# An attention and mixture-of-experts block on one core: new order and new PSUM banks for the attention tiles, with the probabilities-times-values block and the scatters split

## The chip, the cores and the metric

One of the eight cores of a Trainium2 chip runs the whole program. The metric is device time in microseconds (us): the median of three runs of the kernel before is 969.92 us (968.76 to 970.57). Lower is better.

## The reference

x is (4, 1024, 256): four batches of 1024 tokens of width 256. The context has 77 rows per batch. Cut to what is computed:

```python
q = layernorm(x) @ Wq.T + bq              # 16 heads of width 16
k, v = ctx @ Wk.T + bk, ctx @ Wv.T + bv
scores = where(mask == 0, -1e9, q @ k.T / 4)
x1 = x + (softmax(scores) @ v) @ Wo.T + bo
xf = layernorm(x1)
s = sigmoid(xf @ gate_weight.T)           # 32 experts in 8 groups of 4
# keep the 4 best groups (by s + bias), in them the 6 best experts; weights 2.5 * s / sum
routed = sum over the 6 experts e of weight_e * (silu(xf @ g_e.T) * (xf @ u_e.T)) @ dn_e.T
out = x1 + routed + shared expert of width 256
```

## The kernel before, in words

The 4096 tokens are 32 tiles of 128 tokens. The program has four stages: loads and set-up; the **attention loop** over the 32 tiles, which ends with each token's normalised row scattered into six experts' regions of a DRAM buffer `rows`; the **expert loop** over 224 blocks of 128 sorted rows, which adds its results into DRAM accumulators; and the shared expert with the final sum. The change touches the attention loop alone.

Every engine has its own hand-written order for that loop. `over_tiles(step)` (L301) counts n from -LEAD to NT + LAG - 1, and `at_tile(tile, lag, stage)` runs a stage for tile n - lag. So a step of one engine works on up to seven different tiles, and only semaphores tie the engines together. `need(eng, name, t)` waits until tile t's `name` is done; `freed` and `read_out` wait until a buffer or a PSUM bank has been read. Each engine works strictly down its own list.

The stages of one tile t, in the order in which its data passes through them:

- ScalarE `norm1` (L479) makes the normalised input; TensorE `tr_x` (L597) transposes it (2 transposes); ScalarE `ev_xT` (L484) copies it out; TensorE `q_proj` (L604), ScalarE `ev_q` (L489).
- TensorE `qk` (L613) first lays the mask down (4 matmuls, L617), then adds the scores (16, L621). They fill the four banks of `sc_ps`, which are single: the next tile's `qk` waits until this tile's are read.
- VectorE `row_max(0)`, `shift(0)`, then in its next step `row_max(1)`, `shift(1)` (L878 to L894): the row maxima and the subtraction, half of the heads each. `shift(1)` signals `score_sub`.
- ScalarE `exps` (L497) makes all 1232 exponentials of a row; TensorE `tr_p(0)`, `tr_p(1)`, `tr_p(2)` (L626) transpose them in 4, 4 and 2 chunks; ScalarE `ev_pT` (L502) copies the chunks out.
- TensorE `pv` (L641), the probabilities-times-values block: 10 chunks, 20 matmuls of 51 columns in one piece. VectorE `inverse_sums` and `normalise` (L898, L902); TensorE `tr_o` (L651), ScalarE `ev_oT` (L511), TensorE `o_proj` (L658), VectorE `residual` (L908).
- VectorE `x1_stats`, `x1_mean_var`, `x1_var_eps`; GpSimd `inverse_std` (L439) raises the variance to -0.5; VectorE `norm2` (L931); TensorE `tr_x2` (L665), ScalarE `ev_x2T` (L516), TensorE `gate` (L672), ScalarE `gate_exp` (L522).
- VectorE, fourteen small stages from `gate_add` to `row_weights` (L940 to L1003), each on 32 columns or fewer, find the six experts; TensorE `rank` (L679, 3 bf16 matmuls) counts how many earlier tokens each expert has; VectorE `place_chosen`, `place_index` (which writes `dest`) and `count_on` (L1006 to L1012).
- GpSimd `scatter` (L430) waits for `dest` and issues six indirect DMAs of one tile, each with 128 rows.

TensorE's step before (L687) is: `gate`(n-4), `qk`(n), `tr_x`(n+1), `tr_o`(n-2), `tr_p(0)`(n-1), `tr_p(1)`(n-1), `q_proj`(n+1), `o_proj`(n-2), `tr_x2`(n-3), `pv`(n-1), `rank`(n-4), `tr_p(2)`(n). ScalarE's has `exps` and, right behind it, `ev_q`; `rank` uses the bank that `ev_q` reads (`read_out(pe, "qT", t, 5)`).

After the loop each engine writes a block of zero rows behind the end of each expert's region (`store_tails`, L291), GpSimd only when all its scatters are issued. SyncE then waits for all scatters and all tails before it loads the first block of rows for the experts (L379 to L390).

Of the kernel before, what the change touches and what calls it, by code (L numbers as in the profile page):

```python
# [36 lines left out]
def chunk_head(c):  # L37

    return min(P * c // C, H - 3)
# [50 lines left out]
def build(nc, x, mask, wq, wk, wv, wo, bqk, bvo, ctx_t, gate_w, gate_b, egu, edn, sgu, sdn, const_in, ids_in, out):  # L90
# [6 lines left out]
    with ExitStack() as ctx:  # L97
# [119 lines left out]

        xT_ps = bank[1][:, 0:D].rearrange("p (k n) -> p k n", k=KT)
        q_ps = bank[1][:, 0:D]
        pT_ps = [bank[3], bank[2], bank[0]]  # L220
        pv_ps = bank[3][:, 0:H * PV]
        oT_ps = bank[0][:, 0:D]
        y_ps = bank[0][:, 0:D]
        x2T_ps = bank[2][:, 0:D].rearrange("p (k n) -> p k n", k=KT)
        lg_ps = bank[2][:, 0:E]
        rk_ps = bank[1][:, 0:E]
        ps8 = [sc_ps[:, i, :] for i in range(4)] + [b[:, :] for b in bank]
# [70 lines left out]

        LEAD, LAG = 1, 6

# [116 lines left out]
        def _(pool):  # L417
# [11 lines left out]

            def scatter(t, m, s):  # L430
                need(pool, "dest", t)
                need(pool, "xn2", t)
                need(pool, "row_w", t)
                need(pool, "row_id", t)
                for k in range(TOPK):
                    pool.indirect_dma_start(rows[:, :], bass.IndirectOffsetOnAxis(ap=dest[:, m % 2, k:k + 1], axis=0),  # L436
                                            rowb[:, m, :], None).then_inc(scat[m], 16)

# [6 lines left out]
            def step(tile):  # L445
                at_tile(tile, 3, scatter)
                at_tile(tile, 0, inverse_std)
            over_tiles(step)

# [17 lines left out]
        def _(a):  # L467
# [34 lines left out]
            def ev_pT(f):  # L502
                def stage(t, m, s):
                    need(a, f"pT_ps{f}", t)
                    if f == 2:
                        freed(a, "pv", t, 1)
                    n = min(4, NCH - 4 * f)
                    a.activation(pTf[:, 4 * f * P:(4 * f + n) * P], pT_ps[f][:, 0:n * P], ACT.Copy).then_inc(S_[f"pT{f}"], 1)  # L508
                return stage
# [16 lines left out]

            def step(tile):
                at_tile(tile, 2, ev_pT(1))
                at_tile(tile, 1, exps)
                at_tile(tile, 0, ev_q)  # L530
                at_tile(tile, 4, ev_x2T)
                at_tile(tile, -1, norm1)
                at_tile(tile, 1, ev_pT(2))
                at_tile(tile, 4, gate_exp)
                at_tile(tile, -1, ev_xT)
                at_tile(tile, 2, ev_oT)
                at_tile(tile, 1, ev_pT(0))
            over_tiles(step)
# [28 lines left out]
        def _(pe):  # L567
# [29 lines left out]
            def tr_x(t, m, s):  # L597
                need(pe, "xn", t)
                read_out(pe, "place", t, -6)
                for k in range(KT):  # L600
                    last = nc.tensor.transpose(xT_ps[:, k, :], xn[:, m % 2, k * P:(k + 1) * P], ident)
                last.then_inc(S_["xT_ps"], 1)

            def q_proj(t, m, s):  # L604
                need(pe, "xnT", t)
                read_out(pe, "xnT", t, 0)
# [19 lines left out]
            def tr_p(f):  # L626
                def stage(t, m, s):
                    if f == 0:
                        read_out(pe, "o", t, -1)
                    if f == 1:  # L630
                        read_out(pe, "gate_exp", t, -3)
                    if f == 2:
                        need(pe, "probs", t)
                        read_out(pe, "x1", t, -2)
                    for c in range(4 * f, min(4 * f + 4, NCH)):
                        last = nc.tensor.transpose(pT_ps[f][:, (c % 4) * P:(c % 4 + 1) * P],  # L636
                                                   probs[:, m % 2, c * P:(c + 1) * P], ident)
                    last.then_inc(S_[f"pT_ps{f}"], 1)
                return stage

            def pv(t, m, s):  # L641
                read_out(pe, "pT0", t, 0)
                for f in range(3):
                    need(pe, f"pT{f}", t)
                for c in range(NCH):
                    n0 = chunk_head(c) * PV
                    last = mm(pv_ps[:, n0:n0 + 3 * PV], pT[:, c, :], vbd[:, m, c, :, :].rearrange("p a b -> p (a b)"),  # L647
                              start=c == 0, stop=c == NCH - 1, skip_group_check=True)
                last.then_inc(S_["pv"], 1)

            def tr_o(t, m, s):  # L651
                need(pe, "o", t)
                read_out(pe, "pT2", t, 1)
                for k in range(KT):
                    last = nc.tensor.transpose(oT_ps[:, k * P:(k + 1) * P], o[:, m % 2, k * P:(k + 1) * P], ident)
                last.then_inc(S_["oT_ps"], 1)

            def o_proj(t, m, s):  # L658
                need(pe, "oT", t)
                read_out(pe, "oT", t, 0)  # L660
                for k in range(KT):
                    mm(y_ps, oT[:, m % 2, k * P:(k + 1) * P], wo_sb[:, k, :], start=k == 0, stop=False)
                mm(y_ps, onesb[0:3, :], bo3[:, :], start=False, stop=True).then_inc(S_["y_ps"], 1)

            def tr_x2(t, m, s):  # L665
                need(pe, "xn2", t)
                read_out(pe, "pT1", t, 2)
# [11 lines left out]
            def rank(t, m, s):  # L679
                need(pe, "sel", t)  # L680
                need(pe, "selcum", t)
                read_out(pe, "qT", t, 5)
                mm(rk_ps, trib[:, :], sel[:, m % 2, :], start=True, stop=False)
# [3 lines left out]
            def step(tile):  # L687
                at_tile(tile, 4, gate)
                at_tile(tile, 0, qk)
                at_tile(tile, -1, tr_x)  # L690
                at_tile(tile, 2, tr_o)
                at_tile(tile, 1, tr_p(0))
                at_tile(tile, 1, tr_p(1))
                at_tile(tile, -1, q_proj)
                at_tile(tile, 2, o_proj)
                at_tile(tile, 3, tr_x2)
                at_tile(tile, 1, pv)
                at_tile(tile, 4, rank)
                at_tile(tile, 0, tr_p(2))
            over_tiles(step)  # L700


# [93 lines left out]
        def _(v):  # L796
# [101 lines left out]
            def inverse_sums(t, m, s):  # L898
                need(v, "pv", t)
                v.reciprocal(rsum[:, :], pvv[:, :, DH]).then_inc(S_["o_rcp"], 1)  # L900
# [119 lines left out]
            def step(tile):  # L1020
                at_tile(tile, 5, expert_take)
                at_tile(tile, 6, count_on)
                at_tile(tile, 1, row_max(1))
                at_tile(tile, 1, shift(1))
                at_tile(tile, 5, expert_select)
                at_tile(tile, 3, residual)
                at_tile(tile, 3, x1_stats)
                at_tile(tile, 5, chosen_scores)
# [3 lines left out]
                at_tile(tile, 5, place_chosen)  # L1032
                at_tile(tile, 2, inverse_sums)
                at_tile(tile, 2, normalise)
                at_tile(tile, 3, x1_mean_var)
                at_tile(tile, 4, row_ids)
                at_tile(tile, 4, gate_add)
                at_tile(tile, 3, x1_var_eps)
                at_tile(tile, 5, place_index)
                at_tile(tile, 4, sigmoid)  # L1040
                at_tile(tile, 3, norm2)
                at_tile(tile, 4, corrected)
                at_tile(tile, 0, row_max(0))
                at_tile(tile, 4, group_max)
                at_tile(tile, 0, shift(0))
                at_tile(tile, 4, group_top)
                at_tile(tile, 4, group_take)
                at_tile(tile, 4, mask_groups)
                at_tile(tile, 4, expert_top)
            over_tiles(step)  # L1050


# [135 lines left out]
```

## Time and profile before

| what | us |
|---|---|
| median of 3 runs | 969.92 |
| the profiled execution, its device time | 965.83 |
| span of its trace, first to last instruction | 964.2 |
| TensorE busy, share of the span | 843.5 (87%) |
| VectorE busy | 512.8 (53%) |
| GpSimd busy | 567.3 (59%) |
| ScalarE busy | 279.3 (29%) |
| mean granted TensorE clock | 0.883 of 2.4 GHz |

In the profile PE is TensorE's matmuls and PEld its weight loads, DVE is VectorE, ACT ScalarE, POOL GpSimd and SP SyncE. A row of the timeline merges a run of like instructions. Matmuls overlap, so the cost of a group is read from its start to the start of the next group, not from its duration. The granted clock is 1.00 at 2.4 GHz and 0.50 at 1.2 GHz.

### The profile page before, as it was taken

To read this page: it belongs to the slowest core of one execution; us is meant where nothing else is said; L and a number is where in the kernel's file an instruction comes from. 1 tells how busy PE (TensorE), PEld (TensorE's weight loads), DVE (VectorE), ACT (ScalarE), POOL (GpSimd) and SP (SyncE) were. 2 spreads that over 40 slices of the span, in tenths; PEclk is the share of its full clock that TensorE was granted. 3 is DMA by queue.
4 is the path that set the end of the run, shared out by engine and by line. 5 is a ranking of instruction groups with operands and counts; after the bars stand their busy time and mean duration, and the time that the engine had idled before them with its cause. 6 is when DMAs were issued, how large, how long until landed. Compare 5 with 4: busy or idle time off the path is not lost.

```text
span 964.2 us, 16500 instructions
## 1 busy us (share of the span) xinstructions
PE 843.5 (87%) x4963; PEld 687.4 (71%) x4963; DVE 512.8 (53%) x1629; ACT 279.3 (29%) x595; POOL 567.3 (59%) x470
## 2 busy tenths in 40 slices
PE   4998999999999999404989899999998999878996
PEld 3886888888888888303868777777777877754554
DVE  3502678787778878640444444444444444442656
ACT  0002654545455544102322222222222222210110
POOL 0200056666666766770788888888888888882000
PEclk9555987898888878656999999999999999998999
DMA  9699623333333333385789999999999999978786
GB/s 285 205 368 353 217 96 121 128 114 121 119 128 109 129 118 121 138 222 159 110 152 150 154 148 151 151 154 150 151 153 151 151 153 152 151 102 205 227 261 210
DMA packets 144101, 160.03 MB, mean 166 GB/s; under 512 B 17665, under 2 KB 137093, under 8 KB 144018
## 3 DMA queue, kind: packets, MB, share of 16 engines
q0 software_dynamic: 41952, 59.28, 35.3%
q1 hardware_dynamic: 98824, 96.99, 35.0%
q10 hardware_dynamic: 3242, 2.73, 1.1%
q8 instruction: 43, 0.70, 0.3%
q14 instruction: 40, 0.33, 0.1%
HBM read 70.61 MB, written 84.15 MB: 161 GB/s over the span
## 4 chain that ended last, share of the span: by engine, by line
DMA 28%; POOL 25%; issue 21%; PE 18%; DVE 4%; SPq 2%; ACT 0%; DVEq 0%; POOLq 0%
DMA acc<-work 25%; POOL rows L436 18%; POOL acc L457 7%; PE sc_ps L775 6%; PE sc_ps L585 4%; DVE work L1121 2%; PE sc_ps L586 2%; PE bank L786 2%; DMA rows<-padrow 1%; PE sc_ps L734 1%; SPq L294 1%; DVE wgu L1142 1%; DMA wdn<-in_ctx_t 1%; POOL rstd L442 1%; PE bank L647 0%
## 5 line engine op out<-in xcount | busy, mean ns | idle before, releaser
L457 POOL DMA_INDIRECT acc<-work x224 | 347.8, 1553 | 96.7 <-DVE work L1121 59.5
L1121 DVE TENSOR_SCALAR work<-bank,work 128x256 f32<-128x256 f32 x224 | 108.1, 483 | 225.7 <-DMA acc<-work 222.8
L734 PE MATMUL sc_ps<-wgu,work 128*128 x896 | 215.7, 384 | 11.0 <-ACT work L544 10.4
L436 POOL DMA_INDIRECT rows<-work,dest x192 | 189.2, 985 | 56.9 <-issue 55.6
L734 PEld LDWEIGHTS sc_ps<-wgu,work 128*128 128x128 f32 x896 | 163.0, 192 | 32.1 <-issue 14.2
L544 ACT ACTIVATE work<-sc_ps 128x512 f32<-128x512 f32 x112 | 66.9, 597 | 197.7 <-PE sc_ps L719 197.7
L751 PE MATMUL bank<-wdn,work 128*128 x448 | 116.8, 383 | 2.3 <-DVE work L1105 2.3
L719 PE MATMUL sc_ps<-cst,work 128*128 128x128 f32 x448 | 81.4, 284 | 41.9 <-DMA work<-rows 40.6
L719 PEld LDWEIGHTS sc_ps<-cst,work 128*128 128x128 f32 x448 | 55.2, 142 | 68.2 <-DMA work<-rows 34.3
L442 POOL TENSOR_TENSOR rstd<-var,cst 128x1 f32<-128x1 f32 x32 | 18.1, 564 | 126.9 <-DVE var L929 126.9
L549 ACT ACTIVATE work<-sc_ps 128x256 f32<-128x256 f32 x112 | 43.0, 384 | 143.7 <-PE sc_ps L734 143.7
L751 PEld LDWEIGHTS bank<-wdn,work 128*128 128x128 f32 x448 | 77.0, 192 | 9.2 <-issue 3.3
L647 PE MATMUL bank<-vbd,work 128*128 128x51 f32 x640 | 74.8, 272 | 0.0
L647 PEld LDWEIGHTS bank<-vbd,work 128*128 128x128 f32 x640 | 74.0, 192 | 0.3 <-issue 0.2
L1099 DVE TENSOR_TENSOR work<-work,sc_ps 128x256 f32<-128x256 f32 x112 | 46.1, 411 | 38.0 <-ACT work L549 37.1
L775 PE MATMUL sc_ps<-store,wsgu 128*128 128x512 f32 x128 | 57.9, 608 | 5.7 <-DVE work L1121 5.7
L881 DVE TENSOR_REDUCE mx<-sc_ps 128x8 f32<-128x616 f32 x64 | 50.8, 794 | 21.5 <-PE sc_ps L621 21.5
L636 PE MATMUL bank<-cst,work 128*128 128x128 f32 x320 | 58.3, 325 | 1.5 <-ACT work L499 1.4
L499 ACT ACTIVATE work<-work 128x1232 f32<-128x1232 f32 x32 | 39.4, 1230 | 59.3 <-DVE work L889 59.3
L508 ACT ACTIVATE work<-bank 128x512 f32<-128x512 f32 (+1 forms) x96 | 48.1, 525 | 21.7 <-PE bank L636 21.2
L889 DVE TENSOR_TENSOR work<-sc_ps,mx 128x616 f32<-128x616 f32 x64 | 51.2, 799 | 1.2
L775 PEld LDWEIGHTS sc_ps<-store,wsgu 128*128 128x128 f32 x128 | 24.9, 196 | 35.0 <-issue 34.7
(141 smaller groups left out, 1127.8 us busy)
## 6 DMA issues: line engine op xcount, KB each, us to landing
work<-rows SPq DMA_DIRECT2D x224, 144.5 KB, 3.6
wgu<-acc SPq DMA_DIRECT2D x32, 512.0 KB, 6.3
acc<-padrow SPq DMA_DIRECT2D x3, 4224.0 KB, 28.3
wgu<-in_egu SPq DMA_DIRECT2D x4, 2048.0 KB, 16.3
store<-in_x SPq DMA_DIRECT2D x8, 512.0 KB, 8.9
wdn<-in_edn SPq DMA_DIRECT2D x4, 1024.0 KB, 11.3
acc<-work SPq DMA_DIRECT2D x32, 128.0 KB, 1.9
store<-work SPq DMA_DIRECT2D x32, 128.0 KB, 2.0
```

Of the source, the lines that this page charges most:

```text
L436: pool.indirect_dma_start(rows[:, :], bass.IndirectOffsetOnAxis(ap=dest[:, m % 2, k:k + 1], axis=0), rowb[:, m, :], None).then_inc(scat[m] ...
L457: pool.indirect_dma_start(acc[m % R_ACC][:, :], bass.IndirectOffsetOnAxis(ap=xe[:, m, ROW - 1:ROW].bitcast(u32), axis=0), ye[:, m % R_ACC, ...
L544: a.activation(xeT[:, m % 2, :], ps8[m % 2], ACT.Copy).then_inc(S_["xeT"], 1)
L636: last = nc.tensor.transpose(pT_ps[f][:, (c % 4) * P:(c % 4 + 1) * P], probs[:, m % 2, c * P:(c + 1) * P], ident)
L647: last = mm(pv_ps[:, n0:n0 + 3 * PV], pT[:, c, :], vbd[:, m, c, :, :].rearrange("p a b -> p (a b)"), start=c == 0, stop=c == NCH - 1, skip ...
L719: last = nc.tensor.transpose(ps8[m % 2][:, (2 * w + k) * P:(2 * w + k + 1) * P], xe[:, 2 * m + w, k * P:(k + 1) * P], ident)
L734: last = mm(ps8[2 + m % 2][:, w * 2 * I:(w + 1) * 2 * I], xeT[:, m % 2, (2 * w + k) * P:(2 * w + k + 1) * P], wgu[:, bass.ds(e * 512 + k * ...
L751: last = mm(ps8[6 + m % 2][:, w * D:(w + 1) * D], hidT[:, m % 2, w * I:(w + 1) * I], wdn[:, bass.ds(e * D, D)], start=True, stop=True)
L775: last = mm(ps8[2 * h + g].rearrange("p (b n) -> p b n", b=B), wsgu[:, k, g * SI + h * P:g * SI + (h + 1) * P], xs[:, k, :, :], start=k == ...
L881: red(mx4[:, 2 * half:2 * half + 2, :], four(half), AX.X, ALU.max).then_inc(S_[f"score_max{half}"], 1)
L889: last = tt(probs[:, m % 2, 0:HC].rearrange("p (r h c) -> p r h c", r=4, h=4)[:, 2 * half:2 * half + 2], four(half), mx4[:, 2 * half:2 * h ...
L1121: ts(ye[:, r, :], ps8[6 + m % 2][:, w * D:(w + 1) * D], xe[:, 2 * m + w, bass.ds(e + D, 1)], None, ALU.mult).then_inc(S_["ye"], 1)
```

## The change

It does five things. `pv` becomes three stages of 8, 8 and 4 matmuls, each placed elsewhere in the step. The stages of TensorE, ScalarE and VectorE stand in a new order with partly other lags. The PSUM banks of the small results are dealt anew, and the `read_out` waits follow them. GpSimd's six scatters of a tile are issued three before and three behind `inverse_std`. `LEAD` is 2 in place of 1.

```diff
-        xT_ps = bank[1][:, 0:D].rearrange("p (k n) -> p k n", k=KT)
+        xT_ps = bank[0][:, 0:D].rearrange("p (k n) -> p k n", k=KT)
         q_ps = bank[1][:, 0:D]
-        pT_ps = [bank[3], bank[2], bank[0]]
-        pv_ps = bank[3][:, 0:H * PV]
-        oT_ps = bank[0][:, 0:D]
-        y_ps = bank[0][:, 0:D]
-        x2T_ps = bank[2][:, 0:D].rearrange("p (k n) -> p k n", k=KT)
-        lg_ps = bank[2][:, 0:E]
-        rk_ps = bank[1][:, 0:E]
+        pT_ps = [bank[3], bank[3], bank[1]]
+        pv_ps = bank[2][:, 0:H * PV]
+        oT_ps = bank[2][:, 0:D]
+        y_ps = bank[3][:, 0:D]
+        x2T_ps = bank[1][:, 0:D].rearrange("p (k n) -> p k n", k=KT)
+        lg_ps = bank[1][:, 0:E]
+        rk_ps = bank[0][:, 0:E]
...
-        LEAD, LAG = 1, 6
+        LEAD, LAG = 2, 6
...
-            def scatter(t, m, s):
-                need(pool, "dest", t)
...
+            def scatter(half):
+                def stage(t, m, s):
+                    if half == 0:
+                        need(pool, "dest", t)
...
+                    for k in range(half * TOPK // 2, (half + 1) * TOPK // 2):
...
-                at_tile(tile, 3, scatter)
+                at_tile(tile, 3, scatter(0))
                 at_tile(tile, 0, inverse_std)
+                at_tile(tile, 3, scatter(1))
...
+                at_tile(tile, 5, gate_exp)
+                at_tile(tile, -1, norm1)
+                at_tile(tile, 0, ev_xT)
+                at_tile(tile, 2, ev_pT(0))
+                at_tile(tile, 2, ev_pT(2))
+                at_tile(tile, 3, ev_oT)
                 at_tile(tile, 2, ev_pT(1))
+                at_tile(tile, 0, ev_q)
                 at_tile(tile, 1, exps)
-                at_tile(tile, 0, ev_q)
                 at_tile(tile, 4, ev_x2T)
-                at_tile(tile, -1, norm1)
-                at_tile(tile, 1, ev_pT(2))
-                at_tile(tile, 4, gate_exp)
-                at_tile(tile, -1, ev_xT)
-                at_tile(tile, 2, ev_oT)
-                at_tile(tile, 1, ev_pT(0))
...
-            def pv(t, m, s):
-                read_out(pe, "pT0", t, 0)
-                for f in range(3):
+            def pv(f):
+                def stage(t, m, s):
                     need(pe, f"pT{f}", t)
...
+                    if f == 0:
+                        read_out(pe, "oT", t, -1)
+                    for c in range(4 * f, min(4 * f + 4, NCH)):
...
             def rank(t, m, s):
                 need(pe, "sel", t)
                 need(pe, "selcum", t)
-                read_out(pe, "qT", t, 5)
+                read_out(pe, "xnT", t, 6)
...
             def step(tile):
-                at_tile(tile, 4, gate)
+                at_tile(tile, 2, pv(2))
+                at_tile(tile, 1, tr_p(0))
+                at_tile(tile, 1, tr_p(2))
                 at_tile(tile, 0, qk)
-                at_tile(tile, -1, tr_x)
+                at_tile(tile, 5, rank)
                 at_tile(tile, 2, tr_o)
-                at_tile(tile, 1, tr_p(0))
                 at_tile(tile, 1, tr_p(1))
                 at_tile(tile, -1, q_proj)
+                at_tile(tile, 1, pv(0))
                 at_tile(tile, 2, o_proj)
                 at_tile(tile, 3, tr_x2)
-                at_tile(tile, 1, pv)
-                at_tile(tile, 4, rank)
-                at_tile(tile, 0, tr_p(2))
+                at_tile(tile, 1, pv(1))
+                at_tile(tile, -2, tr_x)
+                at_tile(tile, 3, gate)
```

VectorE's new step, as the changed file has it: `mask_groups`(n-5), `place_index`(n-6), `row_max(1)`, `shift(1)`(n-1), `residual`(n-3), `expert_top`, `expert_take`, `chosen_scores`(n-5), `x1_stats`, `x1_mean_var`, `x1_var_eps`(n-3), `inverse_sums`(n-2), `gate_add`(n-4), `expert_select`, `row_ids`(n-5), `sigmoid`(n-4), `sum_guard`(n-5), `corrected`(n-4), `normalise`(n-2), `group_max`(n-4), `count_on`(n-6), `row_max(0)`(n), `sum_inverse`(n-5), `group_top`(n-4), `shift(0)`(n), `norm2`(n-3), `group_take`(n-4), `place_chosen`, `row_weights`(n-5). Before, the six stages between `shift(0)` and `row_max(1)` were `group_top`, `group_take`, `mask_groups`, `expert_top`, `expert_take` and `count_on`.

## Rows read from the trace of the kernel before

**Rows 1.** The page, part 4: shares of the chain by line
```profile
DMA acc<-work 25%; POOL rows L436 18%; POOL acc L457 7%; PE sc_ps L775 6%; PE sc_ps L585 4%; DVE work L1121 2%; PE sc_ps L586 2%; PE bank L786 2%; DMA rows<-padrow 1%; PE sc_ps L734 1%; SPq L294 1%; DVE wgu L1142 1%; DMA wdn<-in_ctx_t 1%; POOL rstd L442 1%; PE bank L647 0%
```

**Rows 2.** Timeline of POOL, 370 to 440 us: start, duration, engine, line, operands
```profile
378.06 1.12 POOL L436 DMA_INDIRECT rows<-work,dest  x1 [0.24 <-issue]
...
394.37 0.57 POOL L442 TENSOR_TENSOR rstd<-var,cst 128x1 f32<-128x1 f32 x1
...
402.62 0.58 POOL L442 TENSOR_TENSOR rstd<-var,cst 128x1 f32<-128x1 f32 x1
...
425.93 5.43 POOL L295 DMA_DIRECT2D rows<-padrow  x10
```

**Rows 3.** Timeline of PE, 219 to 240 us; in brackets the idle before
```profile
219.88 0.18 PE L683 MATMUL bank<-sel,trib 128*128 128x32 bf16 x1 [0.66 <-ACT work L493]
...
224.56 1.91 PE L636 MATMUL bank<-cst,work 128*128 128x128 f32 x8
...
228.77 2.33 PE L647 MATMUL bank<-vbd,work 128*128 128x51 f32 x20
230.94 0.18 PE L683 MATMUL bank<-sel,trib 128*128 128x32 bf16 x1
...
231.02 0.42 PE L636 MATMUL bank<-cst,work 128*128 128x128 f32 x2
231.27 0.53 PE L676 MATMUL bank<-wg_sb,work 128*128 128x32 f32 x4
231.64 0.69 PE L617 MATMUL sc_ps<-repb,maskb 77*128 77x308 bf16 x4
...
232.99 0.44 PE L601 MATMUL bank<-cst,work 128*128 128x128 f32 x2
...
233.49 1.04 PE L636 MATMUL bank<-cst,work 128*128 128x128 f32 x8
234.36 1.06 PE L609 MATMUL bank<-work,wq_sb 128*128 128x128 f32 x8
...
236.70 2.33 PE L647 MATMUL bank<-vbd,work 128*128 128x51 f32 x20
239.70 0.18 PE L683 MATMUL bank<-sel,trib 128*128 128x32 bf16 x1 [0.67 <-ACT work L493]
```

**Rows 4.** Who waited for whom, 100 to 400 us: us in total, times, longest
```profile
PE bank L683 <- ACT work L493: 9.2, 14, 0.7
```

**Rows 5.** Busy time by stretch; columns PE, PEld, DVE, ACT, POOL, granted clock, DMA, GB/s
```profile
220.00:226.00 6.00, 6.00 (x40) 4.98 (x39) 4.19 (x18) 2.19 (x7) 4.03 (x5) 0.50 0.33 117
227.00:239.00 12.00, 12.00 (x108) 10.41 (x106) 9.89 (x41) 6.11 (x14) 7.74 (x9) 1.00 0.33 118
```

**Rows 6.** Timeline of PE, the instruction behind the last score matmul of tiles 5 and 31
```profile
126.94 0.69 PE L601 MATMUL bank<-cst,work 128*128 128x128 f32 x2
...
378.73 0.69 PE L655 MATMUL bank<-cst,work 128*128 128x128 f32 x2
```

**Rows 7.** Timeline of DVE, the same tile
```profile
233.00 0.41 DVE L934 TENSOR_SCALAR work<-work,mv,rstd 128x256 f32<-128x256 f32 x1 [0.30 <-POOL rstd L442]
233.33 0.18 DVE L950 TENSOR_TENSOR sfc<-score,gbias 128x32 f32<-128x32 f32 x1
233.43 0.79 DVE L881 TENSOR_REDUCE mx<-sc_ps 128x8 f32<-128x616 f32 x1
...
234.25 0.80 DVE L889 TENSOR_TENSOR work<-sc_ps,mx 128x616 f32<-128x616 f32 x1
...
236.15 0.79 DVE L881 TENSOR_REDUCE mx<-sc_ps 128x8 f32<-128x616 f32 x1
```

**Rows 8.** Timeline of ACT, the same tile
```profile
237.81 1.23 ACT L499 ACTIVATE work<-work 128x1232 f32<-128x1232 f32 x1 [2.60 <-DVE work L889]
238.94 0.61 ACT L493 ACTIVATE work<-bank,bias_qk 128x128 f32<-128x128 f32 x2
239.45 0.38 ACT L520 ACTIVATE work<-bank 128x256 f32<-128x256 f32 x1
```

More of the change, by code:

```diff
@@ L428, in _ @@
             pool.tensor_tensor(rstd1[:, :], tmp1[:, 0, :], const("half_neg"), ALU.pow).then_inc(S_["rstd1_ready"], 1)
-            def scatter(t, m, s):
-                need(pool, "dest", t)
[L432 to L437, printed above, removed]
+            def scatter(half):
+                def stage(t, m, s):
+                    if half == 0:
+                        need(pool, "dest", t)
+                        need(pool, "xn2", t)
+                        need(pool, "row_w", t)
+                        need(pool, "row_id", t)
+                    for k in range(half * TOPK // 2, (half + 1) * TOPK // 2):
+                        pool.indirect_dma_start(rows[:, :],
+                                                bass.IndirectOffsetOnAxis(ap=dest[:, m % 2, k:k + 1], axis=0),
+                                                rowb[:, m, :], None).then_inc(scat[m], 16)
+                return stage
             def inverse_std(t, m, s):
@@ L504, in stage @@
                     need(a, f"pT_ps{f}", t)
-                    if f == 2:
-                        freed(a, "pv", t, 1)
+                    if t >= 1:
+                        a.wait_ge(S_["pv"], 3 * (t - 1) + f + 1)
                     n = min(4, NCH - 4 * f)
@@ L598, in tr_x @@
                 need(pe, "xn", t)
-                read_out(pe, "place", t, -6)
+                read_out(pe, "place", t, -7)
                 for k in range(KT):
@@ L605, in q_proj @@
                 need(pe, "xnT", t)
-                read_out(pe, "xnT", t, 0)
+                read_out(pe, "pT2", t, -2)
                 for h in range(2):
@@ L628, in stage @@
                     if f == 0:
[L629 to L632, printed above, removed]
                         need(pe, "probs", t)
                         read_out(pe, "x1", t, -2)
+                    if f == 1:
+                        read_out(pe, "pT0", t, 0)
+                    if f == 2:
+                        read_out(pe, "gate_exp", t, -3)
                     for c in range(4 * f, min(4 * f + 4, NCH)):
@@ L639, in tr_p @@
                 return stage
-            def pv(t, m, s):
-                read_out(pe, "pT0", t, 0)
-                for f in range(3):
+            def pv(f):
+                def stage(t, m, s):
                     need(pe, f"pT{f}", t)
[L645 to L649, printed above, removed]
+                    if f == 0:
+                        read_out(pe, "oT", t, -1)
+                    for c in range(4 * f, min(4 * f + 4, NCH)):
+                        n0 = chunk_head(c) * PV
+                        last = mm(pv_ps[:, n0:n0 + 3 * PV], pT[:, c, :], vbd[:, m, c, :, :].rearrange("p a b -> p (a b)"),
+                                  start=c == 0, stop=c == NCH - 1, skip_group_check=True)
+                    last.then_inc(S_["pv"], 1)
+                return stage
             def tr_o(t, m, s):
                 need(pe, "o", t)
-                read_out(pe, "pT2", t, 1)
+                read_out(pe, "o", t, 0)
                 for k in range(KT):
@@ L659, in o_proj @@
                 need(pe, "oT", t)
-                read_out(pe, "oT", t, 0)
+                read_out(pe, "pT1", t, 1)
                 for k in range(KT):
@@ L666, in tr_x2 @@
                 need(pe, "xn2", t)
-                read_out(pe, "pT1", t, 2)
+                read_out(pe, "qT", t, 4)
                 for k in range(KT):
@@ L898, in inverse_sums @@
             def inverse_sums(t, m, s):
-                need(v, "pv", t)
+                need(v, "pv", t, 3)
                 v.reciprocal(rsum[:, :], pvv[:, :, DH]).then_inc(S_["o_rcp"], 1)
@@ L1020, in step @@
             def step(tile):
-                at_tile(tile, 5, expert_take)
-                at_tile(tile, 6, count_on)
+                at_tile(tile, 5, mask_groups)
+                at_tile(tile, 6, place_index)
                 at_tile(tile, 1, row_max(1))
                 at_tile(tile, 1, shift(1))
+                at_tile(tile, 3, residual)
+                at_tile(tile, 5, expert_top)
+                at_tile(tile, 5, expert_take)
+                at_tile(tile, 5, chosen_scores)
+                at_tile(tile, 3, x1_stats)
@@ L1025, in step @@
+                at_tile(tile, 3, x1_mean_var)
+                at_tile(tile, 3, x1_var_eps)
+                at_tile(tile, 2, inverse_sums)
+                at_tile(tile, 4, gate_add)
                 at_tile(tile, 5, expert_select)
-                at_tile(tile, 3, residual)
-                at_tile(tile, 3, x1_stats)
-                at_tile(tile, 5, chosen_scores)
+                at_tile(tile, 5, row_ids)
+                at_tile(tile, 4, sigmoid)
                 at_tile(tile, 5, sum_guard)
-                at_tile(tile, 5, sum_inverse)
@@ L1031, in step @@
-                at_tile(tile, 5, row_weights)
[L1032 to L1049, printed above, removed]
+                at_tile(tile, 4, corrected)
+                at_tile(tile, 2, normalise)
+                at_tile(tile, 4, group_max)
+                at_tile(tile, 6, count_on)
+                at_tile(tile, 0, row_max(0))
@@ L1050, in _ @@
+                at_tile(tile, 5, sum_inverse)
+                at_tile(tile, 4, group_top)
+                at_tile(tile, 0, shift(0))
+                at_tile(tile, 3, norm2)
+                at_tile(tile, 4, group_take)
+                at_tile(tile, 5, place_chosen)
+                at_tile(tile, 5, row_weights)
             over_tiles(step)
```

## The prediction

> **What bounds the kernel now.** I read the chain that ended last first. By line its largest parts are the expert loop's accumulating DMAs (25%) and then POOL's scatters of the attention loop, L436, with 18% [rows 1]. The expert loop is untouched and begins when the last scatter and the tails have landed, so the change is worth what it moves the end of POOL's scatters, 425.93 us in this trace [rows 2]. The POOL timeline shows that those scatters run without a wait only at the end. From one `inverse_std` to the next with nothing to wait for, a tile takes POOL 402.62 - 394.37 = 8.25 us [rows 2]. In the steady loop a tile takes (378.73 - 126.94) / 26 = 9.68 us, counted from behind the scores of tile 5 to behind those of tile 31 [rows 6]. So POOL is starved there, by VectorE's `dest`, which TensorE's pace sets.
>
> TensorE's timeline shows why its pace is 9.68. Tiles come in pairs: 219.88 to 230.94 is 11.06 us, 230.94 to 239.70 is 8.76 [rows 3]. The second has an idle of 0.67 us at its end: `rank` waits for `ev_q`, which stands behind `exps`. This comes 14 times and makes 9.2 us [rows 4]. Without it the second tile is 8.09 us of work. The first tile is longer by 2.97 us, and the stretches say what that is: granted clock 0.50 (1.2 GHz) from 220 to 226 us, right behind the idle, and 1.00 (2.4 GHz) from 227 to 239 [rows 5]. Before this fall TensorE did the 20 matmuls of `pv`, 51 columns each, and then nothing for 0.66 us; behind the `pv` of 228.77, with no idle, the clock stayed [rows 3, 5]. So two things cost: a short idle, and the clock that falls with it. The fall is the larger.
>
> **The change part by part.** TensorE does the same work: 8.09 us a tile at 2.4 GHz, whatever the order. I cost the split of `pv` at nothing (its matmuls are 2.17 / 20 = 0.11 us apart either way, 228.77 to 230.94 [rows 3]; two more places to wait, at 0 to 0.1 us each). What can change is the idle and the clock.
>
> The old loop of waits (scores, softmax, `ev_q`, `rank`, `tr_p(2)`, `gate`, scores) goes: `rank` now waits for `ev_xT`, long done. But the new order closes another. `gate`(n-3) stands last in TensorE's step and needs `ev_x2T`(n-3), which ScalarE does right behind `exps`(n), whose scores were made in this same step. From the scores to `gate` the other engines need:
>
> - 0.15 for the scores to reach VectorE (an estimate; at most the 0.44 from 232.99 to 233.43 [rows 3, 7]);
> - `row_max(0)` to `shift(0)` 0.82, with one more small stage in between 0.10 (233.33 to 233.43), `shift(0)` 0.80, `norm2` 0.33, then `group_take` (two instructions), `place_chosen`, `row_weights`, `mask_groups`, `place_index`, six at 0.10, and from `row_max(1)` to `exps` 237.81 - 236.15 = 1.66: together 4.31 [rows 7, 8];
> - `exps` 1.13 to the next start, an evacuation 0.38 [rows 8], and 0.15 until TensorE starts again (the copies end at 239.55, `rank` starts at 239.70 [rows 3, 8]).
>
> That is 6.12 us. Meanwhile TensorE has the old work from 232.99 to 236.70, 3.71, plus `pv` 2.17, less four transposes of eight (0.87 / 2 = 0.44) and the last fifth of `pv` (0.43), plus `rank` 0.08: 5.09 us [rows 3]. **The new idle is 1.03 us in every tile at full clock**, larger than the 0.67 of every other tile. Behind `gate` (0.37) come `pv(2)` 0.43, `tr_p(0)` 0.44, `tr_p(2)` 0.25 and the scores 1.35: 2.84. A tile takes 6.12 + 2.84 = **8.96 us at full clock**. Its bounds are 8.75 (if the small stages hide behind each other) and 9.15.
>
> **Whether the clock still falls** decides more. The new stretch in front of the scores holds `tr_x2`, 8 matmuls of `pv`, two transposes, 1.03 us of nothing, `gate` with 32 columns, 4 of `pv`, six transposes. The old one held 20 of `pv`, 0.67 of nothing, `rank`, two transposes, `gate`. There is less `pv` and more transposing, but also more idle, and it comes in each tile. I take the falls to go on, in 0.4 of the tiles against 14 in 27 before (between 0.25 and 0.6). Each costs 2.97 us of TensorE's work [rows 3]. If it fell wholly beside the idle it would net 2.97 - 1.03 = 1.94; the part that hits the scores is inside the loop and hides nowhere, so up to 2.97. I take 2.0, nearer the low end as the nearest row pair (19.82 for two tiles against 2 x 8.76, a net 2.3) has a smaller idle to hide in. The pace is 8.96 + 0.4 x 2.0 = 9.76 us; its range is 9.45 to 10.1.
>
> **The scatters in two parts** free `inverse_std` from three of six issues. `norm2` waited 0.30 us for it [rows 7]; in the new order `norm2` stands behind `row_max(0)` and `shift(0)` as well (1.6 us more), and POOL has 9.76 - 8.25 = 1.5 us to spare a tile, so this is hidden and worth 0. Its cover goes if the pace comes near 8.25.
>
> **Start.** TensorE's first steps have the same latencies; `tr_p(0)` (0.44, or twice that at half clock) now stands in front of the scores of tile 1, and `rank` starts one step later. I put the scores of tile 5 0.3 us later (0 to 3).
>
> **End.** `dest` now comes one step later. `place_index`(26) is done 0.15 + 4.31 - 1.66 = 2.8 us behind the scores of tile 31, so scatter 26 starts at about +3.1; before, it started at 378.06, 0.67 ahead of that point [rows 2, 6]. That is +3.8. From there POOL needed 47.87 us; without waits it needs 3 x 8.25 + (425.93 - 402.62 - 0.76) = 47.3 [rows 2]. So the end is 3.2 us later. SyncE's stores hang on `x1` and `xn2T` and are not on this path; the tails and all behind them move with POOL.
>
> **Sum:** 26 x (9.76 - 9.68) + 0.3 + 3.2 = +5.6 us on the profiled execution's 965.83, so 971.4. That execution is 4.1 us under the median of the runs shown; on the median's scale it is 969.92 + 5.6 = 975.5.
>
> **Rivals.** *The clock holds* (the faster side). If the spread-out `pv` and the transposes beside it outweigh the idle, the pace is 8.96 and the loop saves 26 x 0.72 = 18.7, less 3.5: 954.7. For it: tiles without the idle kept the clock [rows 3, 5]; it decides from the point where a fall comes in fewer than about one tile in five. Against it: every one of the 14 idles had a fall behind it, and the new idle is longer.
> The Trainium skill (TensorE: Matmul & The Clock Gate, section Why this matters for your kernels) warns only of idle gaps several times as long as these; by that rule neither the old nor the new idle would lower the clock, which gives this rival's time. The trace disagrees: 0.66 us was enough.
>
> *POOL bounds.* If VectorE's chain is some 0.8 us shorter than I make it and the clock holds, the idle all but goes, and POOL's 8.25 to 8.4 sets the pace: 26 x 1.3 less 2 is about -32, so 938. Against it: the four passes over the scores and `exps` alone are 0.82 + 0.80 + 1.66 + 1.13 = 4.4.
>
> *The clock falls in most tiles.* At 0.6 falls of 2.5 us the pace is 10.46 and the time 969.92 + 20.3 + 3.5 = 993.7. For it: the idle comes in each tile, so each tile can fall.
> The Trainium skill (same page, Part 4) says that transposes do not count as activity; by that the new stretch is the emptier one and this rival the likelier. The trace speaks against it: behind two and then eight transposes at half clock (224.56) it had risen by 227 [rows 3, 5].
>
> **How the numbers follow.** Falls go on (forecast) 0.58, its own range 967 to 983; clock holds 0.27; POOL bounds 0.06; most tiles fall 0.09. A measurement can tell about 0.2%, 1.9 us. Of the forecast case about 0.05 lies below -1.9 and 0.10 within. So faster 0.27 + 0.06 + 0.05 = 0.38, same 0.10, slower 0.52. The range takes in the clock-holds case with its shorter chain (953) and ends at 985, since little of the last rival lies lower.
>
> **What would show it.** The waits should list `gate` (the new line of its matmul) behind ScalarE's L520 copy about 27 times with near 1 us at full clock, and `rank` behind nothing. Steps between the scores should be 8.96 where the clock is 1.00 throughout, and the stretches should still show 0.50 behind a good part of those idles. POOL should wait for `dest` in each tile. A clock of 1.00 from 130 to 380 us would prove the first rival, and an idle under 0.3 us my chain wrong.

## The result, and the profile after

The changed kernel takes **983.07 us** (median of 4 runs, 978.39 to 986.85) against 969.34 for the kernel before (4 runs); the ratio is 1.0146, with a 95% interval of 1.0093 to 1.0200. It is slower, by 13.7 us between the medians. The profiled execution took 986.85 us, the slowest of its four, with a span of 985.2; against the profiled execution of before that is +21.0, so shares of the difference below are shares of 21, and only some two thirds of them are seen between the medians.

The waits of the changed kernel from 100 to 400 us (us in total, times, longest) have the new wait where the prediction put it; line 683 is `gate`'s matmul, line 525 ScalarE's `ev_x2T`. The wait of [rows 4] is gone.

```profile
POOL rows L438 <- DVE dest L1026: 66.4, 26, 5.8
PEld bank L683 <- ACT work L525: 20.0, 23, 1.1
PE bank L683 <- ACT work L525: 15.2, 22, 0.9
```

A tile at full clock, on TensorE's timeline (start, duration, line; in brackets the idle before), from behind the scores of tile 5 to `gate` and the parts after it. It answers to [rows 3]:

```profile
129.41 0.19 PE L690 MATMUL bank<-sel,trib 128*128 128x32 bf16 x1
...
133.42 0.99 PE L653 MATMUL bank<-vbd,work 128*128 128x51 f32 x8
134.25 0.40 PE L606 MATMUL bank<-cst,work 128*128 128x128 f32 x2
135.31 0.60 PE L683 MATMUL bank<-wg_sb,work 128*128 128x32 f32 x4 [0.66 <-ACT work L525]
135.75 0.63 PE L653 MATMUL bank<-vbd,work 128*128 128x51 f32 x4
136.21 0.83 PE L641 MATMUL bank<-cst,work 128*128 128x128 f32 x6
```

The other side of the wait, on VectorE's and ScalarE's timelines; these answer to [rows 7, 8]:

```profile
129.55 0.80 DVE L890 TENSOR_REDUCE mx<-sc_ps 128x8 f32<-128x616 f32 x1 [0.62 <-PE sc_ps L626]
...
130.40 0.78 DVE L898 TENSOR_TENSOR work<-sc_ps,mx 128x616 f32<-128x616 f32 x1
131.10 0.41 DVE L943 TENSOR_SCALAR work<-work,mv,rstd 128x256 f32<-128x256 f32 x1
...
132.01 0.78 DVE L890 TENSOR_REDUCE mx<-sc_ps 128x8 f32<-128x616 f32 x1
```

```profile
133.66 1.23 ACT L504 ACTIVATE work<-work 128x1232 f32<-128x1232 f32 x1 [1.75 <-DVE work L898]
134.80 0.37 ACT L525 ACTIVATE work<-bank 128x256 f32<-128x256 f32 x1
```

Read them as one chain: scores out at 129.41, `row_max(0)` at 129.55, `row_max(1)` at 132.01, `exps` at 133.66, `ev_x2T` from 134.80 to 135.17, `gate` at 135.31. That is 5.90 us, while TensorE had work for 5.08 (up to about 134.49). The gap between starts is 0.82 us; the profile lists 0.66 of it as idle, since the modelled end of the last transpose takes up the rest.

A later tile, in which the clock falls right behind that idle: the six transposes take 1.11 us to the next start in place of 0.67, mask and scores 2.50 in place of 1.36.

```profile
236.31 0.60 PE L683 MATMUL bank<-wg_sb,work 128*128 128x32 f32 x4 [0.77 <-ACT work L525]
236.75 0.63 PE L653 MATMUL bank<-vbd,work 128*128 128x51 f32 x4
237.21 1.32 PE L641 MATMUL bank<-cst,work 128*128 128x128 f32 x6
238.32 1.23 PE L622 MATMUL sc_ps<-repb,maskb 77*128 77x308 bf16 x4
239.48 1.41 PE L626 MATMUL sc_ps<-kbd,work 32*128 32x154 f32 x16
```

Busy time by stretch, columns as in [rows 5] (the granted clock is the third number from the end): ahead of that idle, in the slow stretch, and over the whole loop.

```profile
227.00:235.30 8.30, 8.30 (x82) 7.30 (x81) 7.10 (x33) 4.04 (x10) 5.71 (x7) 1.00 0.37 123
237.50:240.50 3.00, 3.00 (x25) 2.23 (x23) 1.40 (x10) 1.27 (x4) 2.35 (x3) 0.50 0.35 127
130.00:395.00 265.00, 250.35 (x1969) 209.56 (x1967) 182.94 (x832) 127.33 (x283) 166.31 (x182) 0.84 0.32 113
```

The same stretch of the kernel before:

```profile
127.00:378.00 251.00, 242.38 (x1970) 209.74 (x1972) 199.39 (x831) 126.93 (x285) 167.97 (x182) 0.85 0.34 121
```

The clock's mean is nearly the same (0.84 and 0.85), but TensorE stands idle for 14.7 us in place of 8.6, and every microsecond of the longer loop is spent at that mean. Read in steps of 0.25 us from behind the scores of tile 5 to behind those of tile 31, the clock falls 20 times in these 26 tiles (13 before). The changed kernel has a listed idle in front of `gate` in 21 of them, 0.64 to 0.90 us long, and 20 of the 21 have a fall 0.3 to 1.2 us behind them; before, 13 tiles had the idle (0.65 to 0.67), and each of the 13 had a fall. The five tiles without an idle begin at half clock, where TensorE comes late by itself.

The end of the scatters, POOL's timeline, and the edge behind the scores of tile 31; they answer to [rows 2, 6]:

```profile
395.29 0.21 PE L690 MATMUL bank<-sel,trib 128*128 128x32 bf16 x1
```

```profile
398.64 0.96 POOL L438 DMA_INDIRECT rows<-work,dest  x1 [2.97 <-DVE dest L1026]
...
411.24 0.57 POOL L446 TENSOR_TENSOR rstd<-var,cst 128x1 f32<-128x1 f32 x1 [0.85 <-DVE var L938]
...
447.47 2.76 POOL L295 DMA_DIRECT2D rows<-padrow  x5
```

The last scatters are out 21.5 us later, and this lies in three places; what follows them is 0.5 us shorter. The scores of tile 5 are out 129.41 - 126.94 = 2.5 us later; this is there already at tile 0 (89.82 against 87.14), and the traces of the nine experiments made on the changed kernel, whose edits lie behind that point, have the scores of tile 0 anywhere from 86.5 to 88.2. So it is at least for the most part scatter and not the change. The 26 tiles take 265.88 us in place of 251.79, +14.1, a pace of 10.23 us. The end, from there to the last scatter, is 52.18 in place of 47.20, +5.0.

### The profile page after: what moved, and what is told of

It reads as the page before. It is cut to its first block, busy times and chain, and to the rows that moved or that the text cites. A ratio compares the mean times of both kernels' runs of the same rounds, so it can differ in the third digit from the quotient of the medians.

```text
span 985.2 us, 16526 instructions
## 1 busy us (share of the span) xinstructions
PE 857.8 (87%) x4963; PEld 693.1 (70%) x4963; DVE 493.1 (50%) x1629; ACT 280.9 (29%) x595; POOL 565.3 (57%) x470
## 4 chain that ended last, share of the span: by engine, by line
PE 35%; DMA 28%; issue 12%; DVE 12%; POOL 7%; SPq 2%; ACT 2%; DVEq 0%; ACTq 0%; POOLq 0%
DMA acc<-work 25%; POOL acc L462 6%; PE sc_ps L784 6%; PE sc_ps L590 4%; PE bank L641 4%; DVE work L898 4%; PE sc_ps L626 4%; PE bank L653 3%; PE sc_ps L622 3%; PE sc_ps L591 2%; DVE work L1130 2%; PE bank L795 2%; DVE mx L890 2%; PE bank L683 2%; PE bank L614 1%
## 5 line engine op out<-in xcount | busy, mean ns | idle before, releaser
L438 POOL DMA_INDIRECT rows<-work,dest x192 | 187.0, 974 | 114.4 <-DVE dest L1026 67.3
L653 PE MATMUL bank<-vbd,work 128*128 128x51 f32 x640 | 87.9, 278 | 0.0
L653 PEld LDWEIGHTS bank<-vbd,work 128*128 128x128 f32 x640 | 83.2, 200 | 0.4 <-issue 0.2
L1108 DVE TENSOR_TENSOR work<-work,sc_ps 128x256 f32<-128x256 f32 x112 | 46.0, 411 | 38.7 <-ACT work L554 38.7
L641 PE MATMUL bank<-cst,work 128*128 128x128 f32 x320 | 61.9, 340 | 2.2 <-ACT work L504 2.2
L641 PEld LDWEIGHTS bank<-cst,work 128*128 128x128 f32 x320 | 50.0, 183 | 2.9 <-ACT work L504 2.6
```

## The experiments

Theory A, to be tested: the loop scores, softmax, `exps`, `ev_x2T`, `gate` is longer than the work that covers it; the idle that this leaves also brings the clock down. Its rivals stand in the expectations. All times are medians, beside the kernel before on the same chip (968.7 to 969.3). The pace is read on each trace as in the prediction, over 26 tiles, and the clock is the mean over the same tiles.

| kernel | us | ratio to before (95%) | pace | clock |
|---|---|---|---|---|
| changed | 983.1 | 1.0146 (1.009 to 1.020) | 10.23 | 0.84 |
| e1: `ev_x2T` first | 933.0 | 0.963 (0.961 to 0.965) | 8.13 | 1.00 |
| e2: dense filler | 950.4 | 0.980 (0.979 to 0.982) | 8.83 | 1.00 |
| e3: `pv` whole | 945.1 | 0.976 (0.973 to 0.978) | 8.51 | 0.99 |
| e4: before, `ev_q` first | 936.1 | 0.965 (0.963 to 0.967) | 8.45 | 0.98 |
| e5: thin filler | 960.7 | 0.992 (0.989 to 0.996) | 9.09 | 0.97 |
| e6: scatters whole | 991.7 | 1.023 (1.020 to 1.027) | 10.20 | 0.88 |
| e7: e1, scatters whole | 975.2 | 1.006 (1.004 to 1.008) | 9.62 | 0.90 |
| e8: `pv(2)` behind `pv(1)` | 940.1 | 0.970 (0.967 to 0.973) | 8.43 | 1.00 |
| e9: e1 and e8 | 932.2 | 0.963 (0.961 to 0.965) | 8.11 | 1.00 |
| e10b: one dense filler | 952.3 | 0.982 (0.979 to 0.984) | 8.90 | 0.99 |

**e1, the loop opened at ScalarE.**

```diff
                 at_tile(tile, 0, ev_q)
+                at_tile(tile, 4, ev_x2T)
                 at_tile(tile, 1, exps)
-                at_tile(tile, 4, ev_x2T)
```

> The changed kernel with ev_x2T ahead of exps in ScalarE's list, nothing else. Theory A (the loop scores - softmax - exps - ev_x2T - gate makes the idle, and the idle makes the clock fall): gate waits for nothing; the next wait is tr_p(0) for exps, 0.15 + 4.3 + 1.23 + 0.15 = 5.85 us behind the scores, when TensorE gets there at 5.08 + 0.37 + 0.43 = 5.9, so next to no idle, no or few falls, a pace of 8.3 to 8.6 us a tile (POOL's 8.25, TensorE's 8.1) against 10.23: about 983 - 45 = 938 us (932 to 948). Theory B (the thin stretch itself, with few columns a microsecond, lowers the clock, idle or not): falls go on in most tiles, pace 9.5 or more, 965 us or more.

Measured 933.0 us: 50 us under the changed kernel, 36 under the one before. `gate` waits for nothing; what is left is a wait of `tr_p(0)` for `exps`, in some tiles. TensorE's and POOL's timelines of e1:

```profile
257.12 0.53 PE L683 MATMUL bank<-wg_sb,work 128*128 128x32 f32 x4
257.48 0.63 PE L653 MATMUL bank<-vbd,work 128*128 128x51 f32 x4
258.31 0.87 PE L641 MATMUL bank<-cst,work 128*128 128x128 f32 x6 [0.20 <-ACT work L504]
```

```profile
253.79 0.57 POOL L446 TENSOR_TENSOR rstd<-var,cst 128x1 f32<-128x1 f32 x1
...
261.94 0.57 POOL L446 TENSOR_TENSOR rstd<-var,cst 128x1 f32<-128x1 f32 x1
```

POOL now issues scatter behind scatter, 8.15 us from one `inverse_std` to the next in this pair. Until about 210 us the tiles of e1 take 7.93 us, TensorE's own sum, and from then on 8.26 in the mean: POOL has fallen so far behind that VectorE's `norm2` waits for `inverse_std` in each tile (16 times, 8.5 us, from 210 to 343 us; not once from 125 to 210). Theory A holds, and B falls: the thin stretch is still there, and the clock is 1.00.

**e2, the wait left and filled.**

```diff
             def gate(t, m, s):
+                for i in range(3):
+                    mm(bank[2][:, 384:512], ident, ident, start=False, stop=False, skip_group_check=True)
                 need(pe, "xn2T", t)
```

> The changed kernel with three useless fp32 128x128 matmuls into an unused part of the bank of pv in front of gate's wait: the loop of waits stays as long as it is, but TensorE works through most of the 0.65 us. Theory A (idle lowers the clock, and the falls are the larger cost): pace at the loop's 8.83 us with the clock at 1.00, so 26 x (8.83 - 10.23) = -36: about 947 us. Theory C (only the wait's latency counts, the clock is a by-product): no change, 978 us or more. Theory B: also falls, 970 or more.

Measured 950.4 us, the pace 8.83 in all but one tile. The loop is exactly as long as it was at full clock in the changed kernel (129.41 to 138.24 there is 8.83 as well). Useless work gains 33 us, so that much of the changed kernel's time was the clock and not the wait; theory C falls. What the loop itself costs beside e1, whose pace is in part POOL's, is the 17 us from e2 to e1.

**e3 and e8, the parts of `pv`.** e3 puts all three where `pv(1)` stands; e8 moves only `pv(2)` there:

```diff
-                at_tile(tile, 2, pv(2))
...
                 at_tile(tile, 1, pv(1))
+                at_tile(tile, 1, pv(2))
```

> The changed kernel with its three parts of pv put back together where pv(1) stands. Theory A: TensorE's sum is the same, the idle in front of gate stays, the stretch before it is thinner: falls in as many tiles or more (0.73 to 1), pace 10.2 to 10.7, 983 to 996 us; at 2.4 GHz a tile is shorter by the 0.45 of pv(2) that leaves the loop, so a low end of 975. Theory D (the split keeps the clock up, that is its worth): 1005 us or more. Theory E (the split itself costs): below 972.

e3 missed: 945.1 us, where theory A as I had written it said 983 to 996, with a low end of 975. The number lies in the range of theory E, that the split itself costs. I had left out that moving `pv(2)` changes both sides of the same comparison, and had counted only the shorter loop. It takes 0.4 us out of the stretch from `gate` to the scores, which is inside the loop, and puts it into the work that covers the loop. e8 was made to tell that from the number of joints.

> The changed kernel with pv(2) directly behind pv(1) of the same tile; pv(0) stays apart, so the block is still spread in two. Theory I (what e3 took away is the 0.43 us of pv(2) between the end of exps and the scores: it lengthens the loop and shortens the work that covers it): the same as e3, 8.42 us a tile, no listed idle to speak of, clock holds, 943 to 948 us. Theory J (e3 gained by having pv in one piece, through fewer joints): 955 us or more.

Measured 940.1 us with `pv(0)` still apart. TensorE's timeline of e8:

```profile
254.42 1.44 PE L653 MATMUL bank<-vbd,work 128*128 128x51 f32 x12
255.69 0.40 PE L606 MATMUL bank<-cst,work 128*128 128x128 f32 x2
256.30 0.60 PE L683 MATMUL bank<-wg_sb,work 128*128 128x32 f32 x4 [0.21 <-ACT work L525]
256.74 0.89 PE L641 MATMUL bank<-cst,work 128*128 128x128 f32 x6
```

The idle is 0.21 us where it was 0.66, a tile takes 8.42, and the clock is 1.00. So theory I holds for the pace: e3 and e8 both have 8.41 to 8.42 in nearly every tile. Why e8's median is 5 us under e3's, below the range that I gave, was not tried; in the profiled runs the scores of tile 5 are out 2.0 us earlier in e8, e3's last tile before the edge has a fall, behind a listed idle of only 0.32 us, and behind the loop e8 needs 53.3 us to its last scatter where e3 needs 57.3, with waits of POOL for `dest` of up to 2.8 us. So theory E falls too: splitting the block was not what cost, and the place of its last fifth was worth 43 us, the falls that went with it included.

**e4, the same idea in the kernel before.**

```diff
-                at_tile(tile, 1, exps)
                 at_tile(tile, 0, ev_q)
+                at_tile(tile, 1, exps)
```

> The kernel BEFORE with ev_q ahead of exps in ScalarE's list, nothing else. Theory A: rank waits for nothing; tr_p(2) needs exps at 0.44 + 4.35 + 0.03 + 1.23 + 0.15 = 6.2 us behind the scores, when TensorE gets there at 5.96, so an idle of 0.2 at most; falls go, pace 8.3 to 8.6 against 9.68: 969 - 30 = 939 us (932 to 950). Theory F (the wait moves to tr_p(2) at nearly full length and the clock falls as before): 962 to 970 us.

Measured 936.1 us. Nothing of the change is needed for most of what e1 gains: two lines of the old ScalarE list, swapped, make `rank` wait for nothing, with `pv` in one piece, the scatters whole and `LEAD` at 1. One fall is left in the 26 tiles, behind an idle of 0.24 us at `tr_p(2)`. The new PSUM banks and `LEAD` 2 were not taken back by themselves in any run; with the loops opened on both sides, e1 and e4, all the rest of the change makes 3 us.

**e5 and e10b, what the clock answers to.** e5 fills the wait with four matmuls of 8 columns, e10b with one of e2's three.

```diff
+                for i in range(4):
+                    mm(bank[2][:, 384:392], ident, ident[:, 0:8], start=False, stop=False, skip_group_check=True)
```

> As e2_filler, but the filler is four fp32 matmuls of 8 columns each with a full 128x128 weight load: TensorE is occupied for about the same 0.7 us, yet streams next to nothing. Theory A1 (the clock falls when TensorE is unoccupied): clock holds as in e2, pace 8.83, 946 to 953 us. Theory A2 (the clock falls when few columns stream, and an idle is only the extreme of it): falls in about as many tiles as in the changed kernel (19 of 26), 972 to 988 us. I hold A2 for the likelier, as pv with its 51 columns was part of each thin stretch before.

> As e2_filler with one dense filler matmul in place of three: the loop stays at 8.83 us and a listed idle of about 0.43 us stays in front of gate. If the falls grow with the length of the idle: 0.21 us in each tile (e8) made none, 0.66 made falls in 19 of 26 tiles (changed kernel), so somewhere between, 953 to 972 us. If a fall needs no more than some idle: as the changed kernel, 978 or more. If only idles over 0.5 count: 946 to 953.

e5 lies between: 960.7 us over ten runs that scatter from 957 to 972. In its trace no idle is left in front of `gate` in the loop, yet the clock fell three times in the 26 tiles. A2, which I held for the likelier, is mostly wrong: with TensorE occupied the clock stayed up in 23 tiles. But A1 is not whole either, since e2, with the same loop and many columns, had no fall there and is 10 us faster. e10b keeps 0.43 us of idle in nearly every tile and still has a clock of 1.00 to tile 30, 952.3 us, beside e2's 950.4.

So the length of the idle matters: no idle of 0.20 to 0.44 us in e8 and e10b had a fall behind it, and 20 of 21 in the changed kernel did. But it does not decide alone. One tile of e10b has an idle of 0.66 us and keeps its clock, and tile 30 loses it behind one of 0.60; e3 and e4 each have one fall behind a shorter idle (0.32 and 0.24); e6, below, has idles of 1.5 us without a fall. What else decides stays open. The idle of e10b that cost nothing, and the granted clock over the loop of e10b, up to its one fall, and of e5:

```profile
284.17 0.60 PE L685 MATMUL bank<-wg_sb,work 128*128 128x32 f32 x4 [0.66 <-ACT work L525]
```

```profile
129.00:354.00 225.00, 214.08 (x1983) 184.55 (x1981) 179.45 (x819) 124.05 (x278) 161.86 (x177) 1.00 0.37 130
```

```profile
129.00:364.00 235.00, 234.87 (x2169) 207.41 (x2172) 181.98 (x831) 125.95 (x282) 164.90 (x180) 0.97 0.36 127
```

**e6 and e7, the scatters whole again**, in the changed kernel and in e1:

```diff
                 at_tile(tile, 3, scatter(0))
+                at_tile(tile, 3, scatter(1))
                 at_tile(tile, 0, inverse_std)
-                at_tile(tile, 3, scatter(1))
```

> The changed kernel with all six scatters in front of inverse_std, as before. norm2(t) then waits for six issues: from place_index to the next norm2 is 0.3 + 7.6 + 0.25 + 0.57 + 0.1 and from norm2 to place_index 0.75, a loop of 9.5 us. Theory G (that loop is hidden under 10.23): tiles in which the clock fell do not change, tiles at full clock go from 8.83 to at most 9.5, which adds at most 7 x 0.7 = 5 us: 978 to 990 us. Theory H (the split was what cost, POOL's three-and-three making dest late): below 976.

> e1_copy_first with all six scatters in front of inverse_std. The loop norm2 - place_index - six scatters - inverse_std - norm2 of 9.5 us is now the longest, against 7.9 to 8.3 in e1: pace 9.3 to 9.6, + 26 x 1.2 = +31, so 964 us, and more (to 975) if the wait on VectorE makes idles in front of tr_p(0) and the clock falls there. Rival (POOL's sum of work is the same, so the split is worth nothing): 930 to 938 us.

e6 is 991.7 us, 8.6 over the changed kernel and just outside what G gave; H falls. But it did not get there as G says. Its 26 tiles take 265.1 us, 0.8 less than the changed kernel's: many steps grow, to 9.68 us at full clock and to 12.3 with a fall, and the falls go from 20 to 7. Of its 14 idles of 1.5 to 1.9 us only seven have a fall behind them, and of its five of 0.65 none has; here is one without and the next one with, and the clock between them:

```profile
174.84 0.60 PE L683 MATMUL bank<-wg_sb,work 128*128 128x32 f32 x4 [1.50 <-ACT work L525]
184.52 1.04 PE L683 MATMUL bank<-wg_sb,work 128*128 128x32 f32 x4 [1.51 <-ACT work L525]
```

```profile
174.84:184.50 9.66, 8.17 (x76) 6.94 (x77) 7.08 (x33) 4.90 (x11) 6.43 (x7) 1.00 0.34 122
```

What e6 pays inside the attention stage it pays behind the loop: from the scores of tile 31 to the last scatter it takes 55.8 us where the changed kernel takes 52.2, as POOL gets `dest` only every 9.66 us there:

```profile
397.03 1.04 POOL L438 DMA_INDIRECT rows<-work,dest  x1 [1.72 <-DVE dest L1026]
406.70 1.04 POOL L438 DMA_INDIRECT rows<-work,dest  x1 [1.72 <-DVE dest L1026]
```

e7 is 975.2, at the upper end of its expectation. Against e1 its 26 tiles take 38.7 us more and the end 3.5. So the split of the scatters, worth 9 us in the changed kernel and none of it in the loop, is worth 42 where nothing else is in the way. The waits of e7 show the loop, `norm2` (L943) for POOL's `inverse_std` and `tr_p(0)` for `exps` behind it:

```profile
DVE work L943 <- POOL rstd L446: 40.1, 28, 3.6
PE bank L641 <- ACT work L504: 15.8, 17, 1.3
```

**e9, both edits of e1 and e8.**

> The two edits together: ev_x2T ahead of exps, and pv(2) directly behind pv(1). TensorE gets to tr_p(0) at 5.08 + 0.43 + 0.37 = 5.88 us behind the scores either way, exps is done at 5.85, but with pv(2) out of the stretch from tr_p(0) to the scores nothing else changes, as pv(2) stood in front of tr_p(0) already. POOL's 8.25 to 8.3 a tile sets the pace. Theory: 929 to 937 us, not to be told from e1 (933). Rival (the edits add, as each was worth over 40 us alone): below 925.

932.2 us: not to be told from e1. Both kernels end at POOL's pace (e9's tiles take 7.97 us to about 205 us, 8.2 from then on), so the two edits don't add.

## Why the prediction was right or wrong

The direction and the mechanism were right: 975.5 was given, 983.07 measured, at the upper edge of the forecast case's own range (967 to 983). Part of the agreement is luck. On the profiled executions, in which the sum was made, +5.6 us was given and +21.0 measured, and the pace of 10.23 lies above the range of 9.45 to 10.1 that was given for it. The miss of 15.4 us is 12.0 in the loop, 2.2 at the start and 1.8 at the end, less 0.5 behind it. It is smaller between the medians because the profiled execution of the changed kernel was the slowest of its four, and that of the kernel before faster than most.

- **The same work, whatever the order.** Right. 7.93 us a tile in e1, where nothing waits, against the 8.09 read before.
- **The old loop goes, a new one closes at `gate`.** Right, at the place and through the instructions named. Opening it (e1) took 50 us away.
- **Its length.** 6.12 us given, 5.90 measured: `shift(0)` cost 0.70 to the next start and not its whole 0.80, and from `row_max(0)` to `shift(0)` it was 0.85 and not 0.92. From `gate` to behind the scores it is 2.93 where 2.84 was given, so a tile at full clock is 8.83 where 8.96 was given. The prediction's "idle of 1.03" is a gap between starts and was set beside the profile's 0.67, which is shorter by the modelled end of a matmul; like for like it was 0.82 against 0.83 before, so the new idle was never the longer one, only the more frequent.
- **The falls of the clock.** The step that was mis-sized. "In 0.4 of the tiles" was given, between 0.25 and 0.6; 0.77 was measured (20 in 26). The cost of each was nearly right: (10.23 - 8.83) x 26 / 20 = 1.8 us against 2.0. So the falls cost 36.4 us of the 26 tiles where 20.8 was given, 15.6 too few; the shorter tile at full clock gives 3.4 back, which leaves the 12 us by which the loop was missed. The prediction's own rows had a fall behind every one of the 14 idles, and it put the idle into every tile at full clock. Its reason for fewer falls than the 14 in 27 of before, less `pv` and more transposing in that stretch, came with no row. The measured pace lies between the forecast case's 9.76 and the 10.46 of the rival in which most tiles fall, to which 0.09 was given.
- **The split of `pv` at nothing.** Wrong as written. It costs nothing as a split, but its last part stands inside the new loop, and I counted it there (0.43 in the 2.84) without asking what the loop would be without it; e8 shows 43 us, falls included.
- **The scatters in two parts at 0.** Right for the loop of this kernel (265.9 us for 26 tiles, 265.1 with them whole), too low for the whole: undoing it costs 8.6 us between the medians (e6). The profiled executions are 4.5 apart: 3.6 between the last scores and the last scatter, 3.4 behind the scatters, where the kernels are the same, less 1.7 at the start and 0.8 in the loop. The cover named, POOL's spare time, was not the right one to look at; what matters is the latency from `dest` through six issues to `norm2` and the next `dest`, 9.66 to 9.68 us, which lies above the 8.83 of tiles at full clock and shows in full in e7.
- **Start and end.** +0.3 and +3.2 given, +2.5 and +5.0 measured. The start's 2.5 is there at tile 0, ahead of what the prediction named for it, and kernels with the same work up to there differ by as much. Scatter 26 began 3.35 us behind the scores of tile 31, where 3.1 was given; the rest of the end is POOL's waits for VectorE there (0.85 in the row at 411.24, and more such), which the prediction took as none.
- **What would show it.** The waits list `gate` behind the copy 22 times, where about 27 were named; in the tiles that begin at half clock the wait is gone.
- **Rivals.** The clock did not hold. POOL did not bound this kernel; it bounds e1 and e9, where the idle is gone. No run here tests what the transposes do to the clock. The Trainium skill's rule on idle gaps (TensorE: Matmul & The Clock Gate, section Why this matters for your kernels) would have had no fall in any of these kernels. The traces disagree: 20 of the 21 idles of 0.64 to 0.90 us in the changed kernel had one. At 0.43 (e10b) they agree.

The runs leave one more thing open. The changed kernel's own runs spread from 978 to 987, and e5's from 957 to 972, where e2's lie within about 3 us. How many falls each of the unprofiled runs had is not known. The mean granted clock of each whole run is on record: in e5 the two slowest, 970.3 and 972.3 us, have the lowest (0.894 and 0.893, the others 0.903 or more), which fits more falls; in the changed kernel the two slower runs have the higher clock (0.92 against 0.88), so there it explains nothing.

## What to carry to other kernels

In a software pipeline with in-order engines, write down for each wait what the waited-for instruction itself stands behind, down to the work of the same step: a cheap copy listed behind a long activation puts the whole softmax in front of a four-matmul stage. Then compare both sides, the chain's latency and the work that covers it, and move work from inside the loop to its cover (e8) or the copy ahead of the activation (e1, e4): here each was worth more than the whole reordering. A short periodic idle on TensorE must be priced with the clock, from how often such an idle was followed by a fall in the trace at hand: a listed 0.66 us a tile cost 0.8 us as a wait and 1.4 us through the falls behind it.

## What was not expected

- Three useless dense matmuls a tile made the kernel 33 us faster (e2), and one of them 31 us (e10b).
- Idles of 0.43 us in nearly every tile (e10b) brought the clock down once in 26 tiles, behind one of 0.60; idles of about 0.66 (changed kernel) did so 20 times. With matmuls of 8 columns in place of the idle it still fell three times (e5), with dense ones never (e2).
- With the scatters whole (e6) the idles grew to 1.5 us and more, yet the clock fell less often, 7 times in 26 tiles, and the mean clock was higher (0.88 against 0.84). The 26 tiles took nearly the same time all the same, 265.1 us against 265.9.
